# Perceiver layer on one core: keys and values from float32r parts, row sums of halved probabilities, mask in quadrants

## The edit

The context and the weights of keys and values are split into an upper float32r part and the rest; each float32 product becomes three float32r products. ScalarE rounds the context, GpSimd takes the rest. GpSimd adds the two halves (of the key axis) of the probabilities, and the row sums multiply `ones` with that half. The mask product over 128 rows and columns becomes four of 64 by 64. Masks of q are one three-operand product instead of four; the upper q is copied from PSUM by ScalarE; normalisations use broadcast operands. Some buffers move into the last 20 of the 32 rows of `f2_w`, which are loaded after the last row sum. Maxima and values move from stage 1 to stage 0, and the order of the turn and the map of PSUM are new for all engines.

```diff
+        xk_hi, xk_lo, xv_hi, xv_lo = (sb(n, [P, DC, D], F32R) for n in ("xk_hi", "xk_lo", "xv_hi", "xv_lo"))
+        ctx_hi, ctx_lo = (sb(n, [P, DC, RB * SC], F32R) for n in ("ctx_hi", "ctx_lo"))
...
-                sp.wait_ge(S["k_val_mm"], 2 * (tile - 1) + 2)
+                sp.wait_ge(S["k_ctx_lo"], tile)
                 load_ctx(tile)
...
+            sp.wait_ge(S["c_sum_mm"], 32)
+            sp.dma_start(f2_w[:, 12:SP, :], f2.rearrange("(q p) d -> p q d", p=P)[:, 12:SP, :]).then_inc(S["w_f"], 16)
...
+            def ctx_lower():
+                g.tensor_tensor(ctx_lo[:, :, :], ctx_s, ctx_hi[:, :, :].bitcast(F32), ALU.subtract).then_inc(S["k_ctx_lo"], 1)
+
+            def halves_summed(i):
+                pr = probs[ROOM[f"probs{i}"]]
+                g.tensor_tensor(halves[i % 2], pr[:, :, 0:SC], pr[:, :, SC:2 * SC], ALU.add).then_inc(S["c_half"], 1)
...
+            def ctx_upper():
+                a.copy(ctx_hi[:, :, :], ctx_s).then_inc(S["k_ctx_hi"], 1)
...
             def q_masked(l):
-                for j in range(REP):
-                    last = v.tensor_scalar(q_bd[l][:, :, :, j, :], q_t[l][:, :, :, :], cst[:, C_ROW4 + j:C_ROW4 + j + 1], None,
-                                           ALU.mult)
-                last.then_inc(S[f"s_qbd{l}"], 1)
+                shape = [P, DC * RB, REP, T]
+                v.tensor_tensor(q_bd[l][:, :, :, :, :].rearrange("p c b j t -> p (c b) j t"),
+                                q_t[l][:, :, :, :].rearrange("p c b t -> p (c b) t").unsqueeze(2).broadcast_to(shape),
+                                cst[:, C_ROW4:C_ROW4 + REP].unsqueeze(1).unsqueeze(3).broadcast_to(shape),
+                                ALU.mult).then_inc(S[f"s_qbd{l}"], 1)
...
             def keys(m):
+
                 for c in range(DC):
-                    last = mm(one_bank(f"keys{m}"), xk_w[:, c, m * P:m * P + P], ctx_s[:, c, :],
-                              start=(c == 0), stop=(c == DC - 1))
+                    for w, s in ((xk_hi, ctx_hi), (xk_lo, ctx_hi), (xk_hi, ctx_lo)):
+                        last = mm(one_bank(f"keys{m}"), w[:, c, m * P:m * P + P], s[:, c, :],
+                                  start=(c == 0 and w is xk_hi and s is ctx_hi), stop=(c == DC - 1 and s is ctx_lo))
                 last.then_inc(S["k_key_mm"], 1)
...
                     for c in range(DC):
-                        last = mm(one_bank(f"values{b}")[:, s * D:s * D + D], ctx_s[:, c, o:o + P], xv_w[:, c, :],
-                                  start=(c == 0), stop=(c == DC - 1))
+                        for x_part, w in ((ctx_hi, xv_hi), (ctx_hi, xv_lo), (ctx_lo, xv_hi)):
+                            last = mm(one_bank(f"values{b}")[:, s * D:s * D + D], x_part[:, c, o:o + P], w[:, c, :],
+                                      start=(c == 0 and x_part is ctx_hi and w is xv_hi), stop=(c == DC - 1 and x_part is ctx_lo))
...
+                if summed:
+                    for r in range(4):
+                        last = mm(dst[32 * r:32 * r + 32, o:o + P], ones[:, :], halves[i % 2][:, r // 2, r % 2 * P:r % 2 * P + P],
+                                  start=True, stop=True)
+                    last.then_inc(S["c_sum_mm"], 1)
+                    return
...
-                for hv in range(2):
-                    mm(dst[:, hv, :], ident_h, mask_h, start=True, stop=False, skip_group_check=True)
+                for b in range(RB):
+                    for hv in range(2):
+                        rows = slice(hv * HALF, hv * HALF + HALF)
+                        mm(dst[b * T:b * T + T, hv, :], ident_h[rows, rows], mask_h[rows, :], start=True, stop=False,
+                           skip_group_check=True)
```

More of the change, by code:

```diff
@@ L89 @@
 ROOM = {
-    "probs0": 0, "scores0": 6, "probs1": 1, "scores1": 2, "probs2": 2, "scores2": 0,
-    "probs3": 0, "scores3": 6, "values_of": 5, "sums": 4, "spread": 0, "cross_out": 0,
[3 rows of a table removed]
[L95 to L98, removed]
+    "probs0": 1, "scores0": 0, "probs1": 2, "scores1": 6, "probs2": 0, "scores2": 6,
+    "probs3": 1, "scores3": 2, "values_of": 4, "sums": 2, "spread": 6, "cross_out": 4,
[3 rows of a table added]
+    "xf_t": 6, "logits": 3, "perm_t": 5, "sel0": 1, "sel1": 5, "xn_t": 0,
+    "queries": 7, "keys0": 6, "keys1": 7, "values0": 6, "values1": 4, "max0": 0,
+    "max1": 2, "max2": 2, "max3": 0, "nm_t": 0,
+    "fold": 5,
 }
@@ L114, in perceiver_layer @@
         csth = sb("csth", [P, H_N], BF16)
-        xq_w, xk_w, xv_w, xo_w = (sb(n, [P, DC, D]) for n in ("xq_w", "xk_w", "xv_w", "xo_w"))
+        xo_w = sb("xo_w", [P, DC, D])
         lam_v = sb("lam_v", [P, 4, HD])
@@ L133, in perceiver_layer @@
         inter = f1_room[:, :].rearrange("p (q d) -> p q d", d=D)
+        spare = f2_w[:, 12:SP, :].rearrange("p q d -> p (q d)")
+        halves = [spare[:, i * 512:i * 512 + 512].rearrange("p (v n) -> p v n", v=2) for i in range(2)]
+        xk_w, xv_w, xq_w = (spare[:, 1024 + i * 512:1536 + i * 512].rearrange("p (c n) -> p c n", c=DC) for i in range(3))
+        ctx_s = spare[:, 2560:3584].rearrange("p (c n) -> p c n", c=DC)
+        v_x = spare[:, 3584:4608].rearrange("p (s d) -> p s d", d=D)
+        xn = spare[:, 4608:4864]
+        xn_t = spare[:, 4864:5120].rearrange("p (c t) -> p c t", c=DC)
+        xk_hi, xk_lo, xv_hi, xv_lo = (sb(n, [P, DC, D], F32R) for n in ("xk_hi", "xk_lo", "xv_hi", "xv_lo"))
+        ctx_hi, ctx_lo = (sb(n, [P, DC, RB * SC], F32R) for n in ("ctx_hi", "ctx_lo"))
         sel_t = sel_room[:, :].rearrange("p (c s g) -> p c s g", c=DC, s=SLOTS)
@@ L358, in turn @@
             def turn(t0, t1, t2, t3, t4):
+                if t0 is not None:
+                    pool.wait_ge(S["k_ctx_hi"], t0 + 1)
+                    ctx_lower()
+                if t1 is not None:
+                    pool.wait_ge(S["c_probs"], 4 * t1 + 1)
+                    halves_summed(0)
+                    pool.wait_ge(S["c_probs"], 4 * t1 + 2)
+                    halves_summed(1)
                 if t3 is not None:
@@ L364, in turn @@
                     sines(0)
+                if t1 is not None:
+                    pool.wait_ge(S["c_probs"], 4 * t1 + 4)
+                    pool.wait_ge(S["c_sum_mm"], 4 * t1 + 1)
+                    halves_summed(2)
+                    pool.wait_ge(S["c_sum_mm"], 4 * t1 + 2)
+                    halves_summed(3)
+                if t0 is not None:
+                    pool.wait_ge(S["k_qrest"], t0 + 1)
+                    queries_lower()
+                if t3 is not None:
+                    x_and_h(t3)
                 if t4 is not None:
@@ L474, in selected @@
             def selected(tile, c):
-                a.copy(sel_t[:, c, :, tile * TG:(tile + 1) * TG],
-                       one_bank(f"sel{c}").rearrange("p (g s) -> p s g", g=TG)).then_inc(S["s_sel"], 1)
+                to = sel_t[:, c, :, tile * TG:(tile + 1) * TG]
+                a.copy(to, one_bank(f"sel{c}").rearrange("p (g s) -> p s g", g=TG)).then_inc(S["s_sel"], 1)
             def turn(t0, t1, t2, t3, t4):
[L479 to L487, removed]
                 if t0 is not None:
[L489 to L492, removed]
+                    passed(act, "k_val_mm", t0 - 1, 2, 2)
+                    act.wait_ge(S["ctx_in"], 32 * (t0 + 1))
+                    ctx_upper()
                 if t3 is not None:
@@ L513, in turn @@
                 if t4 is not None:
+                    act.wait_ge(S["s_mv"], 2 * t4 + 2)
+                    log_variance(2, "s_rstd")
+                if t0 is not None:
+                    act.wait_ge(S["k_mv"], 2 * t0 + 2)
+                    log_variance(0, "k_rstd")
+                if t3 is not None:
+                    act.wait_ge(S["h_sq1"], t3 + 1)
+                    h_log(1)
+                if t4 is not None:
                     act.wait_ge(S["s_rstd"], 2 * t4 + 1)
@@ L518, in turn @@
                     qkv_out(1)
+                if t1 is not None:
+                    act.wait_ge(S["c_st_mm"], 4 * t1 + 2)
+                    cross_probs(1)
+                if t0 is not None:
+                    act.wait_ge(S["k_rstd"], 2 * t0 + 1)
+                    root(0, "k_rstd")
                 if t2 is not None:
-                    act.wait_ge(S["h_first"], t2 + 1)
-                    h_squares(0)
                     act.wait_ge(S["s_hT_mm0"], t2 + 1)
                     h_turned(0)
[L524 to L527, removed]
                 if t3 is not None:
-                    h_log(1)
+                    act.wait_ge(S["s_raw1"], t3 + 1)
+                    qk_squares(1)
+                    eps_of_h(1)
                 if t2 is not None:
+                    h_squares(0)
+                if t4 is not None:
+                    act.wait_ge(S["s_xfT_mm"], t4 + 1)
+                    xf_turned()
+                if t1 is not None:
+                    act.wait_ge(S["c_half"], 4 * t1 + 1)
+                    act.wait_ge(S["c_pv_mm"], 4 * t1 + 1)
+                    cross_probs(3)
```

(166 more changed lines are left out.)

367 lines of the change are left out of this document (119 added, 248 removed), and 6 rows, old and new, of the table ROOM.

## The program it belongs to

```python
# x (16, 64, 256), ctx (16, 256, 256), all float32
def cross(point, text, ...):            # 16 score heads of 16 elements, 8 value heads of 32
    q = (point @ Wq.T) * scaling; k = text @ Wk.T; v = text @ Wv.T
    attn_w = softmax(q k^T)
    diff = attn_w[:, :, 0] - lambda_full * attn_w[:, :, 1]
    attn = normalised(diff @ v) * (1 - LAMBDA_INIT)
    return attn @ Wo.T
x = x + cross(layernorm(x), ctx, ...)
x = x + two_self_attentions(layernorm(x))     # causal, then causal with a window of 64; 16 heads
x = x + expert_choice_ffn(layernorm(x))       # 64 slots, relu(sel @ f1 + bias) @ f2, scattered back
```

## The kernel as it stood

| | before |
|---|---|
| median of the runs | 359.03 us |
| profiled execution | 360.3 us, span 358.5 us |
| TensorE busy | 328.3 us (92%), 3908 products |
| VectorE / ScalarE / GpSimd busy | 224.9 / 182.6 / 66.2 us |
| chain that ended last | TensorE 84%, VectorE 8%, ScalarE 4% |
| stretch 85 to 115 us | TensorE 30.00, VectorE 19.95, ScalarE 17.09, GpSimd 7.33 us |
| stretch 265 to 295 us | TensorE 21.56, VectorE 18.12, ScalarE 16.66 us; clock 0.94 |
| stretch 295 to 310 us | TensorE 12.09 us; clock 0.53 |

### Profiler output for the unedited kernel

The page is one execution under the profiler, slowest core; times in us unless marked ns, Lnnn a source line. Parts: engine busy times, 40 slices in busy tenths (PEclk is TensorE's granted clock), DMA queues, the critical chain, the costliest instruction groups (busy, mean ns, idle before and its releaser), DMA issues.

```text
span 358.5 us, 9240 instructions
## 1 busy us (share of the span) xinstructions
PE 328.3 (92%) x3908; PEld 232.5 (65%) x3908; DVE 224.9 (63%) x542; ACT 182.6 (51%) x450; POOL 66.2 (18%) x108
## 2 busy tenths in 40 slices
PE   1989899999999999999999999999995968679986
PEld 1576675775776577657765777576672544359984
DVE  1855955856676576757685667667656654124776
ACT  2234373586348445844583557347566352214762
POOL 1302111320332122213121312132013020000000
PEclk9999999999999999999999999999999895559999
DMA  7959097010020001000100020000000000000003
GB/s 239 310 141 389 7 296 236 0 60 2 2 61 3 2 0 60 3 2 2 59 5 0 2 60 3 2 0 3 2 2 0 2 0 2 1 2 3 4 2 117
DMA packets 14313, 18.65 MB, mean 52 GB/s; under 512 B 1088, under 2 KB 13888, under 8 KB 14016
## 3 DMA queue, kind: packets, MB, share of 16 engines
q1 hardware_dynamic: 14272, 18.06, 15.3%
HBM read 17.01 MB, written 1.05 MB: 50 GB/s over the span
## 4 chain that ended last, share of the span: by engine, by line
PE 84%; DVE 8%; ACT 4%; DMA 1%; issue 1%; SPq 1%; DVEq 0%
PE bank L976 12%; PE bank L1050 9%; PE bank L982 7%; PE bank L1035 7%; PE bank L990 6%; PE bank L1082 5%; PE bank L970 5%; PE bank L1093 5%; PE bank L1318 4%; PE bank L1119 3%; PE bank L1028 3%; PE bank L1011 3%; PE bank L1304 3%; PE bank L1077 3%; PE bank L1000 2%; PE bank L1331 2%
## 5 line engine op out<-in xcount | busy, mean ns | idle before, releaser
L708 DVE TENSOR_REDUCE nmax<-bank 128x4 f32<-128x1024 f32 x32 | 38.2, 1219 | 13.1 <-PE bank L1011 13.0
L337 POOL TENSOR_TENSOR rot_s<-raw,cst 128x160 f32<-128x160 f32 x32 | 20.9, 673 | 71.8 <-ACT raw L444 71.8
L982 PE MATMUL bank<-ctx_s,xk_w 128*128 128x512 f32 x64 | 32.0, 630 | 0.0
L990 PE MATMUL bank<-xv_w,ctx_s 128*128 128x256 f32 x128 | 30.6, 382 | 0.9 <-DVE qkv_w L670 0.9
L462 ACT ACTIVATE probs<-bank 128x1024 f32<-128x1024 f32 x16 | 16.4, 1024 | 23.4 <-PE bank L1082 23.4
L990 PEld LDWEIGHTS bank<-xv_w,ctx_s 128*128 128x128 f32 x128 | 23.5, 190 | 4.2 <-DVE qkv_w L670 1.1
L976 PE MATMUL bank<-qkv_w,hn_t 128*128 128x384 f32 x64 | 24.5, 506 | 0.9 <-ACT hn_t L429 0.9
L771 DVE TENSOR_SCALAR q_bd<-q_t,cst 128x256 f32<-128x256 f32 x64 | 21.0, 398 | 5.6 <-ACT q_t L456 5.6
L465 ACT COPY hn_t<-bank 128x256 f32<-128x256 f32 x16 | 5.9, 373 | 34.7 <-PE bank L1100 34.7
L1093 PEld LDWEIGHTS bank<-v_bd,probs 128*64 128x64 f32 x512 | 16.9, 143 | 7.1 <-issue 3.8
L1035 PE MATMUL bank<-q_hi,k_hi 64*128 64x256 f32 x128 | 20.6, 319 | 0.0
(11 more groups left out here) (143 smaller groups left out, 753.0 us busy)
## 6 DMA issues: line engine op xcount, KB each, us to landing
ctx_s<-in_ctx_t SPq DMA_DIRECT2D x16, 256.0 KB, 2.9
f_room<-in_f SPq DMA_DIRECT2D x1, 4096.0 KB, 15.0
f_w<-in_f SPq DMA_DIRECT2D x1, 4096.0 KB, 18.0
out<-x_all SPq DMA_DIRECT2D x8, 128.0 KB, 1.9
x_all<-in_x SPq DMA_DIRECT2D x1, 896.0 KB, 9.4
csth<-in_const_h SPq DMA_DIRECT2D x1, 672.0 KB, 6.9
sel_room<-in_lqkv SPq DMA_DIRECT2D x1, 384.0 KB, 6.2
xk_w<-in_xk SPq DMA_DIRECT2D x1, 256.0 KB, 3.8
```

Source lines behind the costliest of these rows:

```text
L337: last = g.tensor_tensor(rot_s[l][:, :, to], src[:, :, fr], sin, ALU.mult)
L708: v.tensor_reduce(nmax[:, 4 * i:4 * i + 4], two_banks(f"max{i}").rearrange("p v (a s) -> p (v a) s", a=2), AX, ALU.max, negate=True).then_ ...
L982: last = mm(one_bank(f"keys{m}"), xk_w[:, c, m * P:m * P + P], ctx_s[:, c, :], start=(c == 0), stop=(c == DC - 1))
L990: last = mm(one_bank(f"values{b}")[:, s * D:s * D + D], ctx_s[:, c, o:o + P], xv_w[:, c, :], start=(c == 0), stop=(c == DC - 1))
```

## Forecast, written ahead of the run

The prediction took TensorE's command time to bound the steady part. From 359 us it took 21 us of TensorE savings and added 4 us at the start, giving 342 us, between 333 and 352.

## Measured

The kernel now needs 4.5% more time.

The changed kernel takes 375.91 us (median of 11 runs, 371.80 to 376.24) against 359.35 us for the kernel before (10 runs, 355.47 to 360.82): ratio 1.0451, 95% interval 1.0411 to 1.0491. It is slower by 4.5%, where 342 us had been predicted. Medians in this document are over all runs of a kernel and ratios over its fast runs alone; only where GpSimd's new results were made narrow does that move a difference, so there the median of the fast runs, 356.0 us, is used (357.8 over all runs).

The account below looks back on a forecast made before the run.

Parts of the forecast that it names:

- TensorE's savings, 21 us: TensorE's cheaper products: keys and values 8 us, sums 9, mask as quadrants 4 to 5; together 21 us saved.
- GpSimd busy for 16 of 28 us in a turn: GpSimd's half sums (1.46 us each) and lower context part (2.9 us a tile) stay off the path, given slack.
- the way to 385 us: Rival: TensorE waits for GpSimd's half sums at each of 32 parts, 47 us in all; slower had chance 0.05.
- TensorE alone sets the end: In the steady part TensorE, busy 30.00 of 30.00 us, sets the end, so its saved command time is the gain.
- The start, 4 us: At the start the first keys wait for the context's upper part, then the lower one: about 4 us more.
- Masks and normalisations "save a little where nobody waits": On VectorE, masks as one product save a little where nobody waits; no size was given.

## Afterwards

### Why the prediction was wrong

The forecast was 342 us; the measured time is 375.9 us. The main cause: while GpSimd does an addition that reads SBUF, operations of VectorE on two SBUF inputs wait for its end, and TensorE waits behind them. With the new additions (the half sums and the lower part of the context) replaced by memsets of about the same length the changed kernel took 360.3 us, so these waits alone cost 15.6 us. With all long operations of GpSimd made short it took 348.3 us, 27.6 us below the changed kernel.

The Trainium skill states this in "SBUF — State Buffer", section "Who interferes with whom": a VectorE instruction with two SBUF inputs contends with a GpSimd instruction that reads SBUF, not with one that only writes it, and the port pair that the two engines share is an exclusive lock. The runs agree: spare additions in the kernel before made it slower by 3.4%, spare memsets left it at a ratio of 1.000. The same section of the Trainium skill has VectorE operations in a two-port mode, which scalar forms can enter, contend with GpSimd without asking what GpSimd's operation reads; the masks of q in the scalar form, which went from a mean of 388 to 792 ns beside the memsets, agree, though the rows don't show the mode.

Point by point:

- **TensorE's savings, 21 us.** Right in the sum. With TensorE's products of the change alone, on constants and in the old order, its busy time fell by 20.5 us (328.3 to 307.8) and the kernel took 340.2 us. A float32r product of 512 columns steps by 0.23 us, a keys call takes 1.58 us (1.54 was said, 1.71 before), and a values call 1.53 us. The working has a slip: 1.71 and 1.54 us give 0.17 us a call and 5.4 us for 32 calls, not 0.2 to 0.3 us and 8 us. It did no harm, as other keys calls took up to 1.92 us before; by the busy sums of the groups keys and values fell from 62.6 to 55.2 us, 7.4 us.
- **GpSimd busy for 16 of 28 us in a turn, "off the path if the order leaves it slack".** This is the step that failed: GpSimd's new work was put at nothing, since nobody was to wait for its results. It stretches single operations of VectorE from 0.43 to 1.49 us, in a turn where VectorE was already busy for two thirds, and this cost 15.6 us. The lateness of GpSimd, which the prediction did name as the way to 385 us, is worth some 4 to 6 us, and that together with GpSimd's length; TensorE's waits for GpSimd in the changed kernel's profile come to 0.5 us. That 375.9 us lies near 385 us is no merit of that way. The durations themselves were sized well: 1.35 to 1.51 us a half sum (1.46 said), 2.38 us the lower part (2.9 said).
- **TensorE alone sets the end.** True of the kernel before, where it was busy for 30.00 of 30.00 us from 85 to 115 us, and still true with the cheaper products alone in the old order (30.00 again, 340.2 us in all). No longer true of the changed kernel: TensorE is busy for 26.96 us of that stretch and VectorE for 24.06 (19.95 before). So it is not the relief of TensorE that uncovers VectorE's chain, but VectorE's operations under GpSimd's additions, with some part of the new order.
- **The start, 4 us.** The right kind, too large: the first product of the maxima came 2.3 us later.
- **Masks and normalisations "save a little where nobody waits".** With GpSimd's long operations made short the two forms can't be told apart (348.3 and 345.4 us, intervals overlap). In the changed kernel the three-operand forms wait for GpSimd, but so do the scalar normalisations and masks: with the scalar forms put back the kernel took 372.3 us.
- **The clock wasn't in the sum.** Behind idle times of TensorE in the turns stands the lower level of the granted clock (products of 512 columns at 0.43 us a step, for 0.23, behind waits of 2.07 and 0.59 us; mean 0.97 from 30 to 265 us, for 0.99 with the same kinds of products in the old order). The changed kernel's TensorE is busy for 312.1 us where those products in the old order need 307.8: some 4 us, an estimate of the clock's part.

With the new additions made only 8 columns wide the changed kernel took 356.0 us, and with GpSimd's long operation on q made short as well 348.3 us. From 340.2 us (the products alone) to 375.9 us there are 35.7 us: 15.6 from the reads of the additions, 4.3 from their length and lateness, 7.7 from the long operation of GpSimd on q, and 8.1 for all the rest: the three-operand forms (2.8 measured, within the noise), the new order and stages, the rounding on ScalarE. Each part but the first is uncertain by some 2 us. The operation on q was there before the change, in four shorter ones, and the kernel of 340.2 us still has them; what they cost it was not measured, so 8.1 us is, but for the noise, the least that the rest can be. How it divides stays open: no run has the new order with the old products.

### What to carry to other kernels

Moving work from TensorE to GpSimd is not free because nobody waits for GpSimd: in this kernel each of its operations that reads SBUF held up the VectorE operations on two SBUF inputs that started under it, to its end (0.43 to 1.49 us), and spare additions that nobody waited for cost 3.4%. Before such a move, lay the timelines of VectorE and GpSimd side by side and see which VectorE operations would fall under the new ones, and price each at what is then left of GpSimd's operation, up to the whole, rather than at a share. To tell the relief of the busiest engine from what pays for it, build the relief alone: here it gave 340.2 us, all that had been hoped for, so the loss had to lie in the new work and order.

### What the runs showed of the hardware that had not been expected

- Two VectorE operations of 64 by 64 elements, 0.22 us each alone, took 2.61 us under a GpSimd operation of 2.80 us and the one of 0.73 us behind it, the longest single one 1.91 us; the wait goes by GpSimd's operation, not by the size of VectorE's. An operation with one tensor input ran at 0.39 us under a GpSimd operation of 2.38 us.
- A scalar-form operation over 128 by 256 elements was held up by GpSimd's additions (0.41 to 1.30 us). Whether the one over 64 by 64 would be isn't shown, since none ran beside GpSimd.
- GpSimd busy for 61 us more with memsets (66.2 to 127.4) left the kernel before at 360.2 us, ratio 1.000; 57.5 us more with additions (to 123.7) made it 371.2 us, ratio 1.034.
